# A graph aggregation with another split between dense and gathered blocks, and self loops added on VectorE

## The diff under test

- Dense blocks are now the last ones, gathered blocks the first. The first aggregation has 27 dense and 22 gathered blocks, the second 30 and 19.
- A gathered block has 17 tiles, in batches of 6, 6 and 5.
- All 30 adjacencies are still built in the first aggregation, at 14 groups a step instead of 13. The three that only the second one uses are put in between (`built_order`).
- The adjacency has three buffers in both aggregations (two in the first before).
- VectorE adds the identity to an adjacency when it is built, after the one-hots of the fourth group of the next one. The store and the dense matmuls wait for that. Dense blocks have no identity matmul any more; gathered blocks keep theirs.
- Some buffers lie elsewhere.

```diff
-ND = 30
-NG = NT - ND
+DENSE = (27, 30)
+NADJ = max(DENSE)
+NG = NT - DENSE[0]
+NBUILT = NT - NADJ
-TPG = 18
+TPG = 17
-BT = 6
+PARTS = (6, 6, 5)
+AHEAD = 14
-        m.adj = at("adj", R3, [P, 2, P, NT], F16)
+        m.adj = at("adj", R3, [P, 3, P, NT], F16)
...
+def built_order():
+    order, at, extra = [], [], list(range(NBUILT, NG))
+    for i in range(DENSE[0]):
+        if extra and GPB * (len(order) + 2) <= GPB + AHEAD * i:
+            order.append(extra.pop(0))
+        at.append(len(order))
+        order.append(NG + i)
+    return order + extra, at
+
+def groups_of(step):
+    if step < 0:
+        return range(GPB) if step == -1 else range(0)
+    return range(min(GPB + AHEAD * step, GPB * NADJ), min(GPB + AHEAD * (step + 1), GPB * NADJ))
...
+    def self_loops(dve, q):
+        dve.wait_ge(a.s_adj, GPB * (q + 1))
+        diag = m.adj[:, q % 3, :, ORDER[q]]
+        dve.tensor_tensor(diag, diag, m.id16[:, :], ALU.add).then_inc(a.s_loop, 1)
...
     def v_main(dve):
...
+                if g < len(groups):
+                    one_hots(dve, groups[g])
+                    if groups[g] >= GPB and groups[g] % GPB == 3:
+                        self_loops(dve, groups[g] // GPB - 1)
...
     def t_main(pe):
...
-                pe.matmul(acc, m.id16[:, :], table[:, i, :], start=True, stop=False)
...
-                    pe.wait_ge(a.s_adj, (i + 1) * GPB)
-                    adj = m.adj[:, i % 2, :, :]
+                    pe.wait_ge(a.s_loop, PLACE[i] + 1)
+                    adj = m.adj[:, PLACE[i] % 3, :, :]
...
     def a_build
...
-        if g == 0 and k >= 2:
-            act.wait_ge(a.s_kept[k % 2], 16 * (k // 2))
+        if g == 0 and q >= 3:
+            act.wait_ge(a.s_kept[q % 3], 16 * (q // 3))
...
     def s_main(sp):
...
-                sp.wait_ge(a.s_adj, (k + 1) * GPB)
-                sp.dma_start(m.adj_dram[k, :, :, :], m.adj[:, k % 2, :, :]).then_inc(a.s_kept[k % 2], 16)
+                sp.wait_ge(a.s_loop, q + 1)
+                sp.dma_start(m.adj_dram[ORDER[q] - NBUILT, :, :, :], m.adj[:, q % 3, :, :]).then_inc(a.s_kept[q % 3], 16)
```

More of the change, by code:

```diff
@@ L34 @@
 KEYS = WIN * NT
-ND = 30
-NG = NT - ND
+DENSE = (27, 30)
+NADJ = max(DENSE)
+NG = NT - DENSE[0]
+NBUILT = NT - NADJ
 HALF = 64
 WJ = -(-HALF // WIN)
-WP = ND * P // HALF
+WP = NADJ * P // HALF
 WB = P // HALF * WJ
@@ L42 @@
 OHR = 6
-TPG = 18
+TPG = 17
 SLOTS = TPG * P
-BT = 6
-NBAT = NG * TPG // BT
+PARTS = (6, 6, 5)
+PT = len(PARTS)
+BT = max(PARTS)
 GR = 6
+AHEAD = 14
 GOR = 4
@@ L86, in gnn_ffn_kernel @@
         m.agg2 = at("agg2", R1, [P, KC, NP_], F32)
-        m.adj = at("adj", R3, [P, 2, P, NT], F16)
[L88 to L93, removed]
+        m.adj = at("adj", R3, [P, 3, P, NT], F16)
+        m.grows = at("grows", R3 + 37632, [P, GR, BT, 2 * C], F16)
+        m.tmp_g = at("tmp_g", R1 + 50176, [P, 2, C], F32)
+        m.xrows = at("xrows", R3 + 37632, [P, XT, 2 * C], F16)
+        m.oh_x = at("oh_x", R3 + 54016, [P, XT, P], F16)
         m.probs = at("probs", R2 - 256, [P, NT], F32)
@@ L540, in store_table, with __init__, batches, finished @@
     sp.dma_start(m.table_dram[t0 * P:t1 * P, :].rearrange("(t p) c -> p t c", p=P), table[:, t0:t1, :]).then_inc(s_out, 16)
[L543 to L550, removed]
+class Plan:
+    def __init__(self, second):
+        self.nd = DENSE[second]
+        self.ng = NT - self.nd
+        self.dense = range(self.ng, NT)
+        self.nbat = self.ng * PT
+        self.blk0, self.gb0 = second * DENSE[0], second * NG
+        self.bat0 = PT * self.gb0
+    def batches(self, i):
+        return range(self.nbat * i // self.nd, self.nbat * (i + 1) // self.nd) if 0 <= i < self.nd else range(0)
+    def finished(self, i):
+        return [n // PT for n in self.batches(i) if n % PT == PT - 1]
+def built_order():
[6 more added lines that the diff above has]
+    return order + extra, at
+ORDER, PLACE = built_order()
+def groups_of(step):
+    if step < 0:
+        return range(GPB) if step == -1 else range(0)
+    return range(min(GPB + AHEAD * step, GPB * NADJ), min(GPB + AHEAD * (step + 1), GPB * NADJ))
+assert len(groups_of(DENSE[0] - 1)) and not len(groups_of(DENSE[0])) and GPB + AHEAD * DENSE[0] >= GPB * NADJ
+assert all(groups_of(i).start >= GPB * (PLACE[i] + 1) for i in range(DENSE[0]))
+assert all(groups_of(i).stop <= GPB * (PLACE[i] + 3) for i in range(DENSE[0]))
 def window(w):
@@ L562, in aggregate_tensors @@
     take = Place(m, m.work)
+    m.oh_g, m.tmp_d = take("oh_g", [P, GOR, BT, P], F16), take("tmp_d", [P, 2, C], F32)
+    x_at = take.next
     a.oh_r, a.oh_k = take("oh_r", [P, OHR, 2, P], F16), take("oh_k", [P, OHR, 2, KEYS + 1], F16)
-    take = Place(m, m.work)
-    a.again = (m.adj[:, 0, :, :], m.adj[:, 1, :, :], take("adj_c", [P, P, NT], F16)[:, :, :])
+    take = Place(m, x_at)
     a.idl = take("x_idl", [P, P], F16)
@@ L578, in aggregate_tensors @@
     a.s_gat = [S(f"agg_gat{q}") for q in range(GR)]
-    a.s_kept, a.s_back = [S("agg_kept0"), S("agg_kept1")], [S(f"agg_back{q}") for q in range(3)]
+    a.s_kept, a.s_back = [S(f"agg_kept{q}") for q in range(3)], [S(f"agg_back{q}") for q in range(3)]
+    a.s_loop = S("agg_loop")
     a.s_goh, a.s_gused = S("agg_goh"), S("agg_gused")
@@ L590, in aggregate, with in_slot @@
     a = m.agg
-    PT = TPG // BT
-    blk0, bat0, gb0 = second * ND, second * NBAT, second * NG
-    uses = [len(range(q, NBAT, GR)) for q in range(GR)]
+    p = Plan(second)
+    nd, ng, nbat, blk0, bat0, gb0, batches, finished = p.nd, p.ng, p.nbat, p.blk0, p.bat0, p.gb0, p.batches, p.finished
     CHAIN = 21
-    def block_of(g):
-        return ND + g
+    def in_slot(n):
+        return 16 * sum(PARTS[k % PT] for k in range(n % GR, n + 1, GR))
+    landed = [16 * sum(PARTS[k % PT] for k in range(q, Plan(0).nbat, GR)) * second for q in range(GR)]
     def again(eng, before, each, after=None):
@@ L613, in stats, with one_hots @@
         last.then_inc(a.s_stats, 1)
-    def one_hots(dve, k, g):
-        n = k * GPB + g
+    def one_hots(dve, n):
+        k, g = ORDER[n // GPB], n % GPB
         if n >= OHR:
@@ L620, in one_hots @@
             half, j, _ = window(2 * g + i)
-            p = 2 * k + half
-            dve.tensor_scalar(a.oh_r[:, n % OHR, i, :], m.iota_r[:, :], m.keyrem[:, 1, j, p:p + 1], None, ALU.is_equal)
-            last = dve.tensor_scalar(a.oh_k[:, n % OHR, i, :], m.iota_k[:, :], m.keyrem[:, 0, j, p:p + 1], None, ALU.is_equal)
+            w = 2 * (k - NBUILT) + half
+            dve.tensor_scalar(a.oh_r[:, n % OHR, i, :], m.iota_r[:, :], m.keyrem[:, 1, j, w:w + 1], None, ALU.is_equal)
+            last = dve.tensor_scalar(a.oh_k[:, n % OHR, i, :], m.iota_k[:, :], m.keyrem[:, 0, j, w:w + 1], None, ALU.is_equal)
         last.then_inc(a.s_oh, 1)
@@ L629, in gather_one_hots @@
         g, part = divmod(n, PT)
-        for j in range(BT):
+        for j in range(PARTS[part]):
             last = dve.tensor_scalar(m.oh_g[:, n % GOR, j, :], m.iota_r[:, :],
@@ L633, in gather_one_hots, with v_dense_out @@
         last.then_inc(a.s_goh, 1)
-    def v_dense_out(dve, b):
-        dve.wait_ge(a.s_dhi, blk0 + b + 1)
-        dve.scalar_tensor_tensor(m.tmp_d[:, b % 2, :], m.ps[:, 3 + b % 2, 0:C], dis[:, b:b + 1], m.tmp_d[:, b % 2, :],
+    def v_dense_out(dve, i):
+        b = p.dense[i]
+        dve.wait_ge(a.s_dhi, blk0 + i + 1)
+        dve.scalar_tensor_tensor(m.tmp_d[:, i % 2, :], m.ps[:, 3 + i % 2, 0:C], dis[:, b:b + 1], m.tmp_d[:, i % 2, :],
                                  ALU.mult, ALU.add).then_inc(a.s_dev, 1)
     def v_gather_out(dve, g):
-        b = block_of(g)
         dve.wait_ge(a.s_ghi, gb0 + g + 1)
-        dve.scalar_tensor_tensor(m.tmp_g[:, g % 2, :], m.ps[:, 5 + g % 2, 0:C], dis[:, b:b + 1], m.tmp_g[:, g % 2, :],
+        dve.scalar_tensor_tensor(m.tmp_g[:, g % 2, :], m.ps[:, 5 + g % 2, 0:C], dis[:, g:g + 1], m.tmp_g[:, g % 2, :],
                                  ALU.mult, ALU.add).then_inc(a.s_gev, 1)
+    def self_loops(dve, q):
+        dve.wait_ge(a.s_adj, GPB * (q + 1))
+        diag = m.adj[:, q % 3, :, ORDER[q]]
+        dve.tensor_tensor(diag, diag, m.id16[:, :], ALU.add).then_inc(a.s_loop, 1)
     def v_main(dve):
-        for k in range(ND + 2):
+        for k in range(nd + 2):
             mine = batches(k - 1)
-            for g in range(GPB):
-                if k < ND and not second:
-                    one_hots(dve, k, g)
+            groups = groups_of(k - 1) if not second else ()
+            for g in range(AHEAD):
+                if g < len(groups):
+                    one_hots(dve, groups[g])
+                    if groups[g] >= GPB and groups[g] % GPB == 3:
+                        self_loops(dve, groups[g] // GPB - 1)
+                if not second and k == nd and g == AHEAD - 1:
+                    self_loops(dve, NADJ - 1)
                 if g in (0, 4, 9) and (0, 4, 9).index(g) < len(mine):
                     gather_one_hots(dve, mine[(0, 4, 9).index(g)])
-                if g == 6 and 0 <= k - 2 < ND:
```

(104 more changed lines are left out.)

12 lines of the change are left out of this document (6 added, 6 removed).

## The computation

```python
xl = x @ W.T
deg = segment_sum(ones, col)
dis = where(deg > 0, deg ** -0.5, 0)
msg = xl[row] * (dis[row] * dis[col])[:, None]
return segment_sum(msg, col)          # col = dst and all self loops
```

## Baseline

| what | us |
|---|---|
| median of 3 runs | 2234.91 (2225.99 to 2238.01) |
| the profiled execution's own time | 2232.85 |
| its span | 2231.1 |
| TensorE busy | 1693.1 (76%) |
| VectorE busy | 1174.4 (53%) |
| GpSimd busy | 988.1 (44%) |
| ScalarE busy | 870.1 (39%) |

### One profiled run, no edit

The page is one execution under the profiler, slowest core; times in us unless marked ns, Lnnn a source line. Parts: engine busy times, 40 slices in busy tenths (PEclk is TensorE's granted clock), DMA queues, the critical chain, the costliest instruction groups (busy, mean ns, idle before and its releaser), DMA issues. The chain is left out here.

```text
span 2231.1 us, 36217 instructions
## 1 busy us (share of the span) xinstructions
PE 1693.1 (76%) x11076; PEld 1254.6 (56%) x11077; DVE 1174.4 (53%) x4384; ACT 870.1 (39%) x1850; POOL 988.1 (44%) x1026
## 2 busy tenths in 40 slices
PE   0011389989999988874988988884469994999997
PEld 0010155555555668762555545552268994899886
DVE  6626267767667737770122221221978884555554
ACT  3206134444444435650000000001977882545453
POOL 5531556646656300016665666640112332455544
PEclk9999699999999989886999999997589996999999
DMA  9924345545555410134555555544341012122221
GB/s 281 294 35 132 111 156 175 177 152 181 187 177 175 142 39 9 50 124 160 184 179 199 181 199 183 184 149 153 116 131 51 33 39 64 59 66 65 66 60 37
DMA packets 156303, 287.45 MB, mean 129 GB/s; under 512 B 38087, under 2 KB 119794, under 8 KB 148347
## 3 DMA queue, kind: packets, MB, share of 16 engines
q1 hardware_dynamic: 103341, 163.73, 21.5%
q0 software_dynamic: 44528, 113.93, 17.0%
q10 hardware_dynamic: 8320, 8.39, 1.2%
HBM read 204.44 MB, written 96.07 MB: 135 GB/s over the span
## 5 line engine op out<-in xcount | busy, mean ns | idle before, releaser
L885 POOL DMA_INDIRECT grows<-table_dram,gsrc x684 | 654.3, 957 | 552.1 <-issue 186.0
L817 PE MATMUL ps<-table,adj 128*128 128x512 f16 x2450 | 633.3, 388 | 20.0 <-issue 13.6
L817 PEld LDWEIGHTS ps<-table,adj 128*128 128x128 f16 x2450 | 336.7, 142 | 169.7 <-issue 34.5
L622 DVE TENSOR_SCALAR oh_r<-iota_r,keyrem 128x128 f16<-128x128 f16 x780 | 209.0, 269 | 191.8 <-PE ps L752 92.1
L846 ACT ACTIVATE adj<-ps 128x490 f16<-128x490 f32 (+1 forms) x390 | 209.0, 580 | 237.3 <-PE ps L752 140.2
L1568 ACT ACTIVATE hf<-ps,b1f 128x256 f32<-128x256 f32 (+1 forms) x424 | 199.9, 477 | 200.2 <-PE ps L1539 193.6
L637 DVE SCALAR_TENSOR_TENSOR tmp_d<-ps,disP,tmp_d 128x256 f32<-128x256 f32 x30 | 14.5, 484 | 436.8 <-ACT tmp_d L851 224.1
L623 DVE TENSOR_SCALAR oh_k<-iota_k,keyrem 128x246 f16<-128x246 f16 x780 | 233.9, 303 | 8.8 <-issue 8.8
L752 PE MATMUL ps<-oh_k,oh_r 128*128 128x245 f16 x780 | 149.9, 275 | 111.9 <-DVE oh_k L623 43.6
L1599 DVE SCALAR_TENSOR_TENSOR h_lo<-hf,beta,h_hi 128x256 f16<-128x256 f32 (+1 forms) x424 | 194.3, 481 | 68.6 <-ACT h_hi L1563 49.6
L1539 PE MATMUL ps<-xt_hi,fw_hi 128*128 128x256 f32 (+1 forms) x848 | 187.0, 303 | 25.7 <-ACT hf L1568 16.8
(11 more groups left out here) (299 smaller groups left out, 2693.3 us busy)
## 6 DMA issues: line engine op xcount, KB each, us to landing
adj_dram<-adj SPq DMA_DIRECT2D x30, 1568.0 KB
adj<-adj_dram SPq DMA_DIRECT2D x20, 1568.0 KB
adj_c<-adj_dram SPq DMA_DIRECT2D x10, 1568.0 KB
x_sb<-x SPq DMA_DIRECT2D x12, 1024.0 KB
grows<-table_dram,gsrc POOLq DMA_INDIRECT x684
wd_abs<-fwd ACTq DMA_DIRECT2D x8, 1024.0 KB, 5.4
wd_raw<-fwd SPq DMA_DIRECT2D x8, 1024.0 KB, 5.6
in_rows<-sorted_rows SPq DMA_DIRECT2D x56, 128.5 KB
```

Source lines behind the costliest of these rows:

```text
L622: dve.tensor_scalar(a.oh_r[:, n % OHR, i, :], m.iota_r[:, :], m.keyrem[:, 1, j, p:p + 1], None, ALU.is_equal)
L817: last = pe.matmul(acc, adj[:, :, c], table[:, c, :], start=False, stop=c == NT - 1)
L885: pool.indirect_dma_start(m.grows[:, n % GR, j, :], None, m.table_dram, bass.IndirectOffsetOnAxis(ap=m.gsrc[:, g, part * BT + j:part * BT ...
```

## Forecast, written ahead of the run

The prediction took TensorE to bound both aggregations. It summed 32 us (first aggregation's matmuls) + 11 (second's) + 13 (third buffer) - 5 (wait for VectorE's addition) = 51 us saved, so 2184 us, between 2156 and 2218.

## On the chip

About level: a run takes 0.41% more time than it did.

The kernel after takes 2242.36 us (median of 42 runs, 2224.83 to 2264.54), the kernel before in the same comparison 2232.53 us (median of 42 runs). The ratio is 1.0041, with a 95% interval of 1.0025 to 1.0057. The prediction was 2184 us.

A forecast was written before the change was run, and what follows sets the result against it.

The forecast's parts named there:

- TensorE is the bound in both aggregations: Both aggregations: TensorE sets the time, busy 284 of 300 us in the first's second half, 436 of 530 in the second.
- 142 matmuls as 32 us: First aggregation: 142 wide matmuls fewer on TensorE, at 0.226 us each, save 32 us.
- 1.23 us a gather, 459 us for 374, inside the 540 us that remain: First aggregation, GpSimd: 374 gathers at 1.23 us, busy and issue, take 459 us and fit in about 540 us.
- The long wait of 26.8 us is a copy that waits for its buffer to be stored; a third buffer gives back half: TensorE's waits for ScalarE's adjacency copies: 37.2 us, 26.8 at once, read as waiting for a store; half credited, 13 us.
- 5 us for the wait for VectorE's addition: Dense blocks start only after VectorE's addition, issued four groups late; this new wait was set at 5 us lost.
- the strongest way to end slower: VectorE not ahead: 27 steps each wait for four more one-hot groups, 124 us, about 2308 us; chance of slower overall 0.07.
- 11 us in the second aggregation: Second aggregation: 30 identity matmuls and 19 gathered tiles fewer, 49 times 0.226 us, save 11 us.

## Afterwards

### Why the prediction was wrong

The main cause of the outcome is the split of 27 dense and 22 gathered blocks in the first aggregation. With 30 and 19 there and all the rest of the change kept, the kernel took 2205.75 us, 0.9793 of the kernel before on that chip; with the split it takes 1.0041 of it. The split puts 374 indirect gathers into 27 steps instead of 342 into 30, and 66 batches of them instead of 57, so that in 12 steps (a step is one dense block) three batches fall together. Two batches are then issued in one run of 11 or 12 gathers, and until 15.7 or 17.0 us after the start of the run TensorE's semaphore increments are held, up to 8.6 us each in the stall that was followed. ScalarE doesn't get its start, and TensorE runs dry. When the first aggregation's gathers were cut to 4 a batch, which leaves out part of the edges but keeps all of TensorE's matmuls, the step fell from 21.07 to 17.15 us and the kernel to 0.9476 of before.

Point by point:

- **"TensorE is the bound in both aggregations."** It was at 284 of 300 us only because the gathers fitted beside it. The forecast took out 142 matmuls as 32 us; the matmuls did go, but the mean step rose from 17.93 to 21.07 us, and 26 steps times 3.1 us is 82 us. That is the step that failed: 32 gathers more were put at nothing, since TensorE was held to be the bound. The 32 us themselves were not too much: with the gathers cut and all matmuls kept, 26 steps took 446 us, where 29 had taken 520.
- **"1.23 us a gather, 459 us for 374, inside the 540 us that remain."** This was the mis-sized term: 1.23 us is GpSimd's issue. A run of gathers holds TensorE's increments for 1.42 us a gather, seen in runs of 5 to 42 gathers (1.50 in two runs of 4). 374 times 1.42 is 532 us, or 19.7 us a step against TensorE's 17.9. And the cost was looked for in the wrong place, as GpSimd's own time, with room up to the last microsecond. It falls on TensorE's increments long before GpSimd is full: with 11.4 gathers a step (16.2 us), but in runs of 9 and 10, a step took 19.51 us.
- **"The long wait of 26.8 us is a copy that waits for its buffer to be stored; a third buffer gives back half", 13 us.** Wrong. With three buffers the same time was lost, in waits of 9.0 and 17.7 us at the same place. With two buffers, but GpSimd held three batches ahead instead of six, the first step fell from 58.3 to 29.5 us. The wait came from the 42 gathers that GpSimd issues in one run from 212.9 to 265.6 us: ScalarE got its increment at 269.8 us, TensorE went on at 270.6, and the rest of the held increments came at 272.0, 59.1 us after the start of the run. The total of the waits for ScalarE did not tell what ScalarE waited for.
- **"5 us for the wait for VectorE's addition", and as the strongest way to end slower 124 us for one-hots that come late.** Neither mattered. With the self loops put back as they were, the kernel took 1.0019 of before (0.9997 to 1.0041), and the whole change 1.0041 (1.0025 to 1.0057): the intervals overlap. The addition takes 0.76 us, not 0.3, but VectorE has the room.
- **"11 us in the second aggregation."** It gained 26.1 us, and hardly from the matmuls: with the 30 identity matmuls put back it took 502.0 us, and 502.3 us on the same chip in a kernel without them. What is left is 19 gathers fewer (27 us at 1.42). This stage was not bound by TensorE alone either: in the kernel before 23 of its 28 runs of gathers have 12, TensorE stood idle for 83 us of it (69 after) and was at the lower clock level for 90 us (75 after), and with GpSimd three batches ahead it took 505.4 us instead of 524.9, on another chip. That its gain comes from held increments was not tried alone.
- **Left out**: the index loads of 22 blocks instead of 19 start the first aggregation 4 us later (first gather at 217.0, not 212.9; last index load at 163.4, not 159.2 us). In all eight kernels profiled the first gather comes 53.4 to 53.7 us behind the last index load.

The balance: three steps fewer are 54 us gained at 17.93, 26 longer steps are 82 us lost, the start is 4 us later, the startup 1 us shorter: 31 us lost in the first aggregation. 26 us come back in the second and 1 us in between, and 6 us are lost behind it, unexplained: 10 us in all between the two spans.

Why increments of TensorE wait for gathers of GpSimd is not known: the runs show the law (1.42 us a gather), not the mechanism. The data of the gathers are there before: the last packets of the run of 42 start 4.9 us before the burst. Batches spread evenly over the steps, so that two never join, were not tried.

### What to carry to other kernels

Count indirect gathers by how long a run of them holds other engines' increments, and not by the issue time in GpSimd's row, and keep the runs short: here runs of six cost TensorE little, and runs of nine and more made it stand still. Batches spread so that no two join would be the thing to try first. When an engine's wait is long, follow it until an engine is found that waits for nothing; here the rows named ScalarE, and behind it stood a semaphore increment that came 8.6 us after its matmul. And a limit on how far a producer may run ahead can be worth more than a larger ring: three batches instead of six gave 2.4% on the kernel before, and some 1% on the kernel after (0.9929 against 1.0041).

### What the hardware showed that was not expected

- TensorE's semaphore increments come 0.01 us behind the matmul's end, or in a burst behind a run of gathers: 8.6 us after the first of 6 gathers, 15.7 of 11, 17.0 of 12, 34.2 of 24, 59.1 of 42.
- The burst is not tied to the gathers' data alone: their last packets started 0.6 us before it in a run of 11, and 4.9 us before it in the run of 42.
- VectorE's one-hots, 0.2 us apart otherwise, came 1.4 us apart while the run of 42 was under way.
- Each stall of 5 to 9 us was followed by some 7 us at a granted clock near the lower level, 0.60 on average in the one shown.
- An addition of the identity to a diagonal whose elements lie 98 bytes apart took 0.76 us for 128 columns on VectorE, where a one-hot of the same width, another instruction on neighbouring elements, took 0.27.
